# A graph network's attention stages: messages, sums and additions five groups behind the gathers instead of four, terms loaded earlier, and a narrower merge

### Which function is being tuned?

```python
def _hgt_layer(x, Wk, Wq, Wv, Wa, Watt, Wmsg, pri, skip, src, dst, etype):
    ...
    k_e, q_e, v_e = (k[src], q[dst], v[src])
    ...
    a = (kw * q_e).sum(-1) * pri[:, etype].T / np.float32(np.sqrt(D))
    amax = jax.ops.segment_max(a, dst, num_segments=n)
    ea = jnp.exp(a - amax[dst])
    att = ea / jax.ops.segment_sum(ea, dst, num_segments=n)[dst]
    h = jax.ops.segment_sum(m * att[:, :, None], dst, num_segments=n).reshape(n, H * D)
    h = h @ Wa
    alpha = jax.nn.sigmoid(skip)
    return h * alpha + x * (1.0 - alpha)
```

### Which lines change?

In the attention stages `LAG` becomes 5; the guard turn and the exponential keep the old distance of a batch (`BATCH`). The terms of a batch are loaded seven groups ahead, with the first two batches' loads at the start. The additions get one semaphore per place in a batch. A tiny value, set into the totals at the start, replaces the bound before the division. In the merge, one pick per group takes the place of two, over a combined 320-column operand in place of 288 and 32 columns, and the first two picks are made between the steps of the opening chain.

```diff
+TINY = 1e-30
...
-        end_nodes = sb("end_nodes", [P, NT, CHUNKS * 2])
+        end_nodes = sb("end_nodes", [P, NT, CHUNKS])
...
-                        for k, edge in enumerate((0, STEPS * P - 1)):
-                            sp.dma_start(end_column[0:n, b * 2 + k:b * 2 + k + 1],
-                                         of_groups[b * P:b * P + n, edge:edge + 1],
-                                         allow_slow_non_contiguous=True).then_inc(ends_in, 16)
+                        sp.dma_start(end_column[0:n, b:b + 1], of_groups[b * P:b * P + n, 0:1],
+                                     allow_slow_non_contiguous=True).then_inc(ends_in, 16)
...
-                messages_ready, summed, spill_kept, added = s("messages_ready"), s("summed"), s("spill_kept"), s("added")
+                messages_ready, summed, sums_kept = s("messages_ready"), s("summed"), s("sums_kept")
+                added = [s(f"added{r}") for r in range(BATCH)]
...
-                LAG = BATCH
+                LAG = BATCH + 1
...
-                        soon = U.shift(BATCH)
-                        if U.c == 0 and soon.exists:
-                            load_terms(soon.w, soon.turn, U.n)
+                        soon = U.shift(2 * BATCH - 1)
+                        if U.c == 1 and soon.exists:
+                            if not soon.fixed or soon.w > 1:
+                                load_terms(soon.w, soon.turn, U.n + BATCH - 1)
...
                     load_terms(0, 0, 0)
+                    load_terms(1, 1, 0)
...
+                    v.memset(AGG[:].rearrange("p t (h w) -> p t h w", w=HW)[:, :, :, DH], TINY).then_inc(cleared, 1)
+                    dve.wait_ge(cleared, 2)
...
                             agg = AGG[:, done.tile(dve), :].rearrange("p a c -> p (a c)")
-                            dve.wait_ge(spill_kept, done.n + 1)
-                            need(dve, added, done.n)
-                            v.tensor_tensor(agg, agg, spill[:, done.c, :], ALU.add).then_inc(added, 1)
+                            dve.wait_ge(sums_kept, done.n + 1)
+                            earlier = done.shift(-1)
+                            if earlier.exists:
+                                dve.wait_ge(added[earlier.c], earlier.w + 1)
+                            v.tensor_tensor(agg, agg, sums[:, done.c, :], ALU.add).then_inc(added[done.c], 1)
...
-                        if U.c == 0 and U.shift(-LAG).exists:
+                        if U.c == 0 and U.shift(-BATCH).exists:
...
-                            need(act, added, done.n - BATCH + 1)
                             if not done.fixed or done.n >= BATCH:
+                                act.wait_ge(added[done.c], done.w)
                                 act.wait_ge(row_out[done.c], done.w * 16)
-                            nc.scalar.copy(spill[:, done.c, :], sum_bank[done.r % 2][:, 0:H * HW]).then_inc(spill_kept, 1)
+                            nc.scalar.copy(sums[:, done.c, :], sum_bank[done.r % 2][:, 0:H * HW]).then_inc(sums_kept, 1)
...
-                        for k, (cols, rhs) in enumerate(((slice(0, SUM), spill), (slice(SUM, SUM + H), last_less))):
-                            for b in range(CHUNKS):
-                                last = nc.tensor.matmul(into[:, cols], pick[0:chunk(b), j % PICKS, b, k, :],
-                                                        rhs[0:chunk(b), b, :], start=(b == 0), stop=(b == CHUNKS - 1))
+                        for b in range(CHUNKS):
+                            last = nc.tensor.matmul(into[:, 0:SUM + H], pick[0:chunk(b), j % PICKS, b, :],
+                                                    spill[0:chunk(b), b, :], start=(b == 0), stop=(b == CHUNKS - 1))
...
-                        shape = [P, CHUNKS * 2, P]
+                        shape = [P, CHUNKS, P]
...
-                        v.tensor_scalar(below[:, k], total[:, :, DH], 1e-30, None, ALU.max).then_inc(bounded, 1)
-                        dve.wait_ge(bounded, j + 1)
-                        v.reciprocal(below[:, k], below[:, k]).then_inc(inverted, 1)
+                        v.reciprocal(below[:, k], total[:, :, DH]).then_inc(inverted, 1)
```

More of the change, by code:

```diff
@@ L411, in list_steps @@
                 end_node = t("end_node", [P, NG, 2])
-                end_column = t("end_column", [P, CHUNKS * 2])
+                end_column = t("end_column", [P, CHUNKS])
                 tile_start = t("tile_start", [P, NT])
@@ L769, in _ @@
                     link(v.tensor_scalar(tile_start[:, :], node_tiles, float(NPT), None, ALU.mult))
-                    dve.wait_ge(ends_in, 16 * CHUNKS * 2)
-                    cells = [P, NT, CHUNKS * 2]
+                    dve.wait_ge(ends_in, 16 * CHUNKS)
+                    cells = [P, NT, CHUNKS]
                     v.tensor_tensor(end_nodes[:], end_column[:, None, :].to_broadcast(cells),
@@ L1121, in attend @@
                 weighted = t("weighted", [P, 2, BATCH, STEPS, H, HW])
-                spill = t("spill", [P, BATCH, H * HW])
+                sums = t("sums", [P, BATCH, H * HW])
                 pace, index_ready = s("pace"), s("index_ready")
@@ L1163, in step @@
                         if done.exists:
-                            sp.wait_ge(spill_kept, done.n + 1)
-                            sp.dma_start(spilled[done.at(), :], spill[P - 1:P, done.c, :]).then_inc(row_out[done.c], 16)
+                            sp.wait_ge(sums_kept, done.n + 1)
+                            sp.dma_start(spilled[done.at(), :], sums[P - 1:P, done.c, :]).then_inc(row_out[done.c], 16)
                     sp.wait_ge(terms_cleared, 1)
                     load_terms(0, 0, 0)
+                    load_terms(1, 1, 0)
                     loads = load_next(sp, loaded)
@@ L1271, in step @@
                             pe.wait_ge(messages_ready, late.n + 1)
-                            need(pe, spill_kept, late.n - 1)
+                            need(pe, sums_kept, late.n - 1)
                             for u in range(STEPS):
@@ L1308, in step @@
                                                  ACT.Exp).then_inc(weights_ready, 1)
-                            before = U.shift(-LAG)
+                            before = U.shift(-BATCH)
                             seen = ENDS_SEEN[:, before.w, :] if before.fixed else ENDS_SEEN[:, bass.ds(before.w, 1), :].rearrange("p a k -> p (a k)")
@@ L1423, in after_attention @@
                 ENTRIES = 2 * NG
-                spill = t("spill", [P, CHUNKS, SUM])
-                last_less = t("last_less", [P, CHUNKS, H])
+                spill = t("spill", [P, CHUNKS, SUM + H])
                 seen = t("seen", [H, NG // BATCH, BATCH, 2])
@@ L1428, in after_attention @@
                 most = t("most", [H, ENTRIES])
-                less = t("less", [H, NG, 2])
-                pick = t("pick", [P, PICKS, CHUNKS, 2, P])
+                less = t("less", [H, 1 + ENTRIES])
+                pick = t("pick", [P, PICKS, CHUNKS, P])
                 merged = t("merged", [P, 2, SUM])
@@ L1438, in after_attention @@
                 spill_ready, gate_ready, gate_exped = s("spill_ready"), s("gate_ready"), s("gate_exped")
-                picked, corrected, scaled_up, joined, bounded, inverted, divided = (
-                    s(k) for k in ("picked", "corrected", "scaled_up", "joined", "bounded", "inverted", "divided"))
+                picked, corrected, scaled_up, joined, inverted, divided = (
+                    s(k) for k in ("picked", "corrected", "scaled_up", "joined", "inverted", "divided"))
                 turned, kept, multiplied, scaled, mixed = (
@@ L1467, in _ @@
                     for b in range(CHUNKS):
-                        sp.dma_start(spill[0:chunk(b), b, :], spilled[b * P:b * P + chunk(b), :]).then_inc(spill_in, 16)
+                        sp.dma_start(spill[0:chunk(b), b, 0:SUM], spilled[b * P:b * P + chunk(b), :]).then_inc(spill_in, 16)
                     if following:
@@ L1502, in _ @@
                             last = nc.tensor.matmul(bank[5][0:chunk(b), (b * 2 + k) * H:(b * 2 + k + 1) * H],
-                                                    less[:, b * P:b * P + chunk(b), k],
+                                                    less[:, 0:ENTRIES].rearrange("p (g k) -> p g k", k=2)[:, b * P:b * P + chunk(b), k],
                                                     ident[0:H, 0:H], start=True, stop=True)
@@ L1569, in _ @@
                     act.wait_ge(chain, LESS_AT)
-                    nc.scalar.activation(less[:].rearrange("p g k -> p (g k)"), most[:, :], ACT.Exp).then_inc(exped, 1)
+                    nc.scalar.activation(less[:, 1:1 + ENTRIES], most[:, :], ACT.Exp).then_inc(exped, 1)
                     act.wait_ge(gate_ready, 1)
@@ L1622, in choose @@
                     def choose(j):
-                        shape = [P, CHUNKS * 2, P]
+                        shape = [P, CHUNKS, P]
                         need(dve, corrected, j - PICKS + 1)
```

(17 more changed lines are left out.)

### What does the profiler show before the change?

How to read it: one execution, slowest core, us unless ns; L and a number is a source line. 1 busy time by engine, 2 the same in 40 slices (tenths; PEclk the granted TensorE clock), 3 DMA queues, 4 the chain that set the end, 5 groups by cost and what they waited for, 6 DMA issues and landing times. The chain is left out here.

```text
span 4402.1 us, 75347 instructions
## 1 busy us (share of the span) xinstructions
PE 3694.5 (84%) x14348; PEld 2313.8 (53%) x14349; DVE 2690.1 (61%) x5987; ACT 1026.3 (23%) x2937; POOL 2690.7 (61%) x2782
## 2 busy tenths in 40 slices
PE   5977777777878778776999999997989999999977
PEld 2434444444434434434666666665656666666654
DVE  4233333333334343335888888887468888888875
ACT  1300000000000000002333333332333333333321
POOL 0067777777577777774666666663046666666631
PEclk9978889898687777778999999999999999999987
DMA  4444444444243333334666666663156666666620
GB/s 146 135 145 123 134 123 124 133 124 128 91 120 114 119 114 118 114 115 146 191 196 194 194 193 194 195 191 103 66 156 194 195 193 194 193 194 192 194 86 24
DMA packets 253278, 648.95 MB, mean 147 GB/s; under 512 B 68167, under 2 KB 109766, under 8 KB 248094
## 3 DMA queue, kind: packets, MB, share of 16 engines
q0 software_dynamic: 176128, 541.37, 42.7%
q1 hardware_dynamic: 69098, 80.44, 5.8%
q10 hardware_dynamic: 7908, 25.70, 1.7%
HBM read 578.84 MB, written 68.44 MB: 147 GB/s over the span
## 5 line engine op out<-in xcount | busy, mean ns | idle before, releaser
L957 POOL DMA_INDIRECT c_rows<-table,c_index x1368 | 1303.5, 953 | 604.4 <-issue 307.9
L1041 PE MATMUL bank<-c_rows,c_onehot 128*128 128x256 f32 x2736 | 1065.6, 504 | 418.5 <-DMA c_rows<-table,c_index 325.0
L1041 PEld LDWEIGHTS bank<-c_rows,c_onehot 128*128 128x128 f32 x2736 | 548.8, 233 | 937.4 <-DMA c_rows<-table,c_index 403.4
L849 POOL DMA_INDIRECT t1a_rows<-table,t1a_index x688 | 684.5, 995 | 517.0 <-ACT t1a_index L831 231.3
L985 DVE TENSOR_TENSOR OWN<-OWN,bank 128x256 f32 x684 | 288.0, 421 | 1024.4 <-PE bank L1041 978.4
L849 POOL DMA_INDIRECT t0a_rows<-table,t0a_index x688 | 680.4, 989 | 349.7 <-issue 159.2
L1274 PE MATMUL bank<-t1a_weighted,t1a_onehots 128*128 128x288 f32 x1376 | 417.0, 426 | 2.0 <-DVE t1a_weighted L1214 1.9
L1274 PE MATMUL bank<-t0a_weighted,t0a_onehots 128*128 128x288 f32 x1376 | 417.0, 426 | 2.0 <-DVE t0a_weighted L1214 1.9
L1245 PE MATMUL bank<-OWN,t0a_onehots 128*128 x1376 | 365.5, 388 | 31.6 <-issue 31.2
L1245 PE MATMUL bank<-OWN,t1a_onehots 128*128 x1376 | 364.2, 387 | 31.1 <-issue 30.7
L978 DVE TENSOR_TENSOR c_onehot<-iota_free,local 128x256 f32<-128x256 f32 x684 | 286.2, 418 | 37.9 <-issue 21.2
(11 more groups left out here) (293 smaller groups left out, 4486.3 us busy)
## 6 DMA issues: line engine op xcount, KB each, us to landing
c_rows<-table,c_index POOLq DMA_INDIRECT x1368, 2.7
table<-p_stage ACTq DMA_DIRECT2D x20, 1008.0 KB
table<-c_stage SPq DMA_DIRECT2D x20, 1008.0 KB
t0a_resets<-step_resets SPq DMA_DIRECT2D x344, 32.1 KB
t1a_resets<-step_resets SPq DMA_DIRECT2D x344, 32.1 KB
t0a_rows<-table,t0a_index POOLq DMA_INDIRECT x688, 3.7
t1a_rows<-table,t1a_index POOLq DMA_INDIRECT x688, 3.7
table<-c_stage SPq DMA_DIRECT2D x20, 504.0 KB
```

The lines of the kernel that those rows point to most:

```text
L849: nc.gpsimd.indirect_dma_start(out=rows[:, U.slot, u, 0:width], out_offset=None, in_=table, in_offset=bass.IndirectOffsetOnAxis(ap=index_n ...
L957: nc.gpsimd.indirect_dma_start(out=rows[:, U.slot, u, :], out_offset=None, in_=table, in_offset=bass.IndirectOffsetOnAxis(ap=index_now[:, ...
L1041: last = nc.tensor.matmul(bank[U.r % 2][:, 0:D], onehot[:, U.slot, u, :], rows[:, U.slot, u, :], start=(u == 0), stop=(u == STEPS - 1))
```

### What were the times without the change?

| | us |
|---|---|
| time before, median of 3 (lowest, highest) | 4407.92 (4407.19, 4409.22) |
| the profiled execution, its time and its span | 4403.95, 4402.1 |
| attention stages, by the first and last one-hots L1316 | 2028.5 to 3023.5 and 3239.6 to 4225.0 |
| span 3300 to 4200: busy TensorE, VectorE, ScalarE, GpSimd | 847, 805, 352, 619 of 900 |
| mean of one L1274 matmul, 128x288 | 0.426 |
| granted TensorE clock, span 230 to 2200, 3300 to 4200, 4200 to 4402 | 0.81, 1.00, 0.77 of full |

### Faster or slower?

The kernel now needs 38.5% more time.

| | before | after |
|---|---|---|
| median (lowest, highest), us | 4407.56 (4403.06, 4409.22) | 6106.59 (6081.8, 6115.9) |
| ratio, 95% interval | | 1.3848 (1.3804 to 1.3892) |
| profiled execution: time, span | 4403.95, 4402.1 | 6081.8, 6080.0 |
| first to last one-hots, layer 1 and layer 2 | 995.0, 985.4 | 1870.9, 1843.7 |

The kernel is 38% slower. The two attention stages took 1734 us more, by the first and last start of the one-hots (L1316 before, L1322 after). The rest, convolutions and merges, is 56 us shorter by the spans (4402.1 and 6080.0 us).

What follows compares the result with a forecast made beforehand. The prediction took a one-step loop from sum to sum, through ScalarE's held-back one-hots, to bound the attention stages in place of TensorE. Its terms were 4408 + 1300 + 200 - 30 = 5880 us, range 5600 to 6150.

Steps and rivals of the forecast that it cites:

- a loop over two steps into one over a single step: Attention stages: one-hot U+3 waits for the sum of step U+1, with copy, addition, scores and messages in order behind it.
- The length of the step: Attention stages: sum, one-hots, copy, addition, scores, messages and 0.07 us to the next sum take 4.1 us.
- The batch: Attention stages: four steps of 4.1 us plus 2.8 us at the batch's end make 19.2 us, from 11.6.
- The loop's term: Attention stages: each batch takes 7.6 us more, x172, adding 1300 us.
- The clock's term: Attention stages: TensorE idles some 1.4 us per step; partly lowered clock costs 0.2 to 0.4 us a step, about +200.
- The gains: Both merges: fewer narrow pick matmuls, half of the 0.95 us pick and one bound operation save 30 us.
- The earlier terms load: Attention stages: loading terms earlier frees 40 us a layer at most, off the new loop.
- The strongest way to the other side: Attention stages: one-hots' wait isn't in the loop, terms load's stall and exponentials' wait go; 4320 us; faster 0.05.

### Why was the prediction right in the cause and in the time, and off in its terms?

- The main cause of the slowdown is a wait on a ring of buffers that the change didn't touch. In step U ScalarE makes the one-hots for group U+3, and they go into the slot of group U-5. With the lag of five, TensorE sums U-5 one step later, and ScalarE, in order, holds its copy of the sum before back behind that wait. The prediction said that this turns a loop over two steps into one over a single step. With the lag alone put back to four the kernel took 4284.7 us, against 6106.6, so all of the slowdown is the lag's. With the copy moved ahead of the one-hots, lag five, it took 4780.2 us; with the one-hots also made in two halves, so that only one of them waits for the sum, 4468.9 us.
- The length of the step was predicted at 4.1 us, from the links sum, one-hots, copy, addition, scores, messages, read off the trace of the kernel before. The changed kernel's steps at full clock are 4.01 to 4.19 us. The links keep their durations; only what stands at the end of the chain had changed. The batch was predicted at 19.2 us without loss of clock, and is 18.9 us in the kernel with extra matmuls in TensorE's gaps, whose results nobody reads and with which the clock held. The loop's term was predicted at 1300 us. From the kernel before to that one the two attention stages grew from 1980 to 3204 us, by 1224 us.
- The clock's term was predicted at 200 us and is 532 us, the changed kernel less the one with work added in TensorE's gaps (the four executions of the changed kernel give 507 to 541). This is the mis-sized term. The direction was right: the granted clock fell from 1.00 to 0.75 in the attention stage after TensorE began to wait 0.5 to 0.8 us twice a step and about 2.2 us once a batch. The size failed at the step from clock to time. The prediction priced a slower sum only, 0.2 to 0.4 us a step. At 1.2 GHz the query (2.07 us in place of 1.13) and the sum (2.29 in place of 1.24) are so long that the other loop, through the query, ends last, and a step takes 5.66 us.
- The Trainium skill, page "TensorE: Matmul & The Clock Gate", section "A second HAM failure mode: psum-queue depth-cycling", tells of a kernel whose TensorE idles briefly but often between groups of matmuls, so that its clock goes back and forth between the two levels. The trace agrees: sums of 1.23 and 2.15 us follow each other in one timeline, 4.01 us apart.
- The gains were predicted at 30 us for the merges. Outside the attention stages the changed kernel is 56 us shorter than the one before, most of it from the last one-hots to the end (177 to 127 us). In that stage the clock rose too, from 0.73 to 0.92. The earlier terms load was put at up to 40 us a layer, off the new loop. With the lag of four, where there is no such loop, the attention stages are 61 us shorter than before; what it gives with the lag of five no run shows.
- The time came out in the range partly by luck. By the spans of the profiled executions the terms are 1224 for the loop, 511 for the clock in the attention stages and 56 gained outside them, 1678 us together, where the prediction had 1300 + 200 - 30 = 1470. The loop was priced 76 us too high and the gains 26 us too low, against 311 us missing from the clock. With these two as predicted and the clock at what it really cost, the time would have been about 6190 us (5880 - 200 + 511), above the range of 5600 to 6150. If the added matmuls cost any time themselves, the clock's share is larger still.
- The strongest way to the other side, that the wait isn't in the loop, did not hold. The gathers, released later, were not in the sum at all. In the changed kernel they cost next to nothing: VectorE waits 2.8 us for rows in layer 1. In the kernel with the copy first and the one-hots in halves it waits 44.2 us there, and 184 us are left over the kernel with the lag of four. The late rows are likely a part of these; how large a part stays open.

### What carries over to other kernels?

Before a consumer is moved further back in a software pipeline, add up each ring that the moved stage frees. The slots must cover the distance at which that stage itself runs plus the lead of the stage that fills them. Here the sum runs one step behind `LAG`: 5 + 3 = 8 slots were just enough at a lag of four, and 6 + 3 = 9 were wanted at a lag of five. With 8 the kernel still ran through, only with a loop that closed a step earlier. A ring of 9 slots or a lead of two was not tried. Then follow what stands in order behind the new wait on that engine, since the instruction behind it can cost more than the wait itself: here the order of two ScalarE instructions was worth 1326 us. Where a chain of waits, not TensorE, sets the pace, price its matmuls at both clock levels, and see which loop ends last at each.

### What did the runs show of the hardware that I had not expected?

- Useless work made a kernel faster. Some 0.6 us of extra matmuls per step, 1.9 us of them once a batch, and a doubled distance matmul raised the granted clock in the attention stage from 0.75 to 1.00 and took 532 us off 6107, though no wait between engines was taken away.
- Not every idle TensorE loses clock. With the copy first, it waits about 0.8 us in three of four steps and the clock stays at 1.00; with a second wait per step and one of about 2.2 us per batch it falls to 0.75.
- Wider matmuls were the quicker ones: in the last stage those of 320 columns took 473 ns, where those of 288 had taken 727, at a granted clock of 0.92 instead of 0.73. The wait for the pick had halved, from 19.2 to 9.2 us; that this raised the clock is likely but was not tried apart from the rest of the merge.
